# Attention and dense layers in one program: ELU of three chunks inside attention, weights split in the last chunk, b4 by a product, upper parts first

**Trace summary.** The page is one execution under the profiler, slowest core; times in us unless marked ns, Lnnn a source line. Parts: engine busy times, 40 slices in busy tenths (PEclk is TensorE's granted clock), DMA queues, the critical chain, the costliest instruction groups (busy, mean ns, idle before and its releaser), DMA issues. The chain is left out here.

```text
span 834.4 us, 14809 instructions
## 1 busy us (share of the span) xinstructions
PE 687.1 (82%) x5649; PEld 602.2 (72%) x5650; DVE 621.1 (74%) x915; ACT 467.3 (56%) x749; POOL 239.1 (29%) x193
## 2 busy tenths in 40 slices
PE   4999859999999999999999725777864699999600
PEld 3677529999999999999999723655642488888500
DVE  6587978888899889988988595897879834343454
ACT  4654879888888888888888133545363011112000
POOL 1700001122222221122222295542040423232375
PEclk9899959999999999999999957999975599999955
DMA  9120011111011111100000088141113255555497
GB/s 312 59 74 26 0 51 51 53 52 52 29 50 52 52 52 52 52 26 2 2 2 2 3 294 326 50 153 51 50 51 105 64 169 159 170 158 169 147 298 250
DMA packets 37994, 78.66 MB, mean 94 GB/s; under 512 B 4592, under 2 KB 5872, under 8 KB 37904
## 3 DMA queue, kind: packets, MB, share of 16 engines
q1 hardware_dynamic: 32256, 59.24, 20.1%
q0 software_dynamic: 5680, 18.62, 8.7%
HBM read 59.23 MB, written 20.45 MB: 95 GB/s over the span
## 5 line engine op out<-in xcount | busy, mean ns | idle before, releaser
L600 ACT ACTIVATE sg<-p_s,d_bias 128x512 fp8e4<-128x512 f32 x512 | 299.0, 747 | 49.4 <-PE p_s L679 49.4
L698 PE MATMUL p_acc<-uv,sg 128*128 128x195 bf16 x2048 | 258.0, 248 | 2.8 <-DVE sg L613 2.8
L704 PE MATMUL p_acc<-uv,m 128*128 128x195 bf16 x2048 | 257.9, 248 | 0.0
L698 PEld LDWEIGHTS p_acc<-uv,sg 128*128 128x128 fp8e4 x2048 | 181.2, 98 | 7.5 <-DVE sg L613 3.7
L704 PEld LDWEIGHTS p_acc<-uv,m 128*128 128x128 fp8e4 x2048 | 180.5, 98 | 0.5 <-DVE m L618 0.3
L584 POOL TENSOR_TENSOR sums<-sums,scale 128x520 f32<-128x520 f32 x32 | 44.5, 1389 | 354.2 <-DVE sums L629 354.2
L618 DVE TENSOR_TENSOR m<-sg,adj 128x512 uint32<-128x512 uint32 x128 | 102.6, 801 | 4.4
L613 DVE SCALAR_TENSOR_TENSOR sg<-sg,adj 128x512 uint32<-128x512 uint32 x128 | 100.1, 782 | 7.4 <-ACT sg L600 7.3
L629 DVE TENSOR_REDUCE sums<-p_acc 128x130 f32<-128x390 f32 x128 | 72.1, 564 | 42.3 <-PE p_acc L704 33.6
L1270 ACT ACTIVATE xt_hi<-p_t 128x512 fp32r<-128x512 f32 x39 | 23.3, 598 | 119.1 <-PE p_t L1412 119.1
L1355 DVE TENSOR_TENSOR ring<-p_y,eb_bc 128x512 f32<-128x512 f32 x39 | 27.0, 692 | 73.7 <-PE p_y L1426 72.1
(11 more groups left out here) (244 smaller groups left out, 1025.2 us busy)
## 6 DMA issues: line engine op xcount, KB each, us to landing
adj_in<-in_adj_t SPq DMA_DIRECT2D x32, 512.0 KB, 3.6
y_d<-ring SPq DMA_DIRECT2D x39, 256.0 KB, 3.3
ew_raw<-in_expert_w SPq DMA_DIRECT2D x8, 1024.0 KB, 10.4
num<-in_x SPq DMA_DIRECT2D x4, 1024.0 KB, 7.1
xn_d<-num SPq DMA_DIRECT2D x4, 1024.0 KB, 4.6
out_x<-x SPq DMA_DIRECT2D x16, 256.0 KB, 4.2
xs<-in_x SPq DMA_DIRECT2D x3, 1024.0 KB, 10.9
eb_bc<-in_expert_b SPq DMA_DIRECT2D x8, 256.0 KB, 4.8
```

The lines of the kernel that those rows point to most:

```text
L600: act.activation(sg[:, half % RH, g % GH, j, :], p_s[:, n % 2, :], ACT.Sign, bias=d_bias[:, t, h:h + 1], saturate=False).then_inc(sign_don ...
L698: pe.matmul(p_acc[:, i, DXX // 2:DXX], sg[:, ring, g, j, here], uv[:, first + j, h, 1].rearrange("p k d -> p (k d)"), start=(first + j == ...
L704: mm = pe.matmul(p_acc[:, i, 0:DXX // 2], m1[:, ring, g, j, here], uv[:, first + j, h, 0].rearrange("p k d -> p (k d)"), start=False, stop ...
```

**Timings so far.**

| | before |
|---|---|
| median of 3 runs | 836.21 us |
| profiled execution | 836.25 us, span 834.4 us |
| PE busy | 687.1 us (82%) |
| DVE busy | 621.1 us (74%) |
| ACT busy | 467.3 us (56%) |
| POOL busy | 239.1 us (29%) |
| mean granted clock | 0.908 |

**Reference program.**

```python
Wh = einsum('nf,hfd->hnd', layernorm(x), W)
e = leaky_relu(Wh @ a1 [:, :, None] + Wh @ a2 [:, None, :], 0.2)
att = softmax(where(adj > 0, e, -9e15))
enc = concat_heads(elu(att @ Wh))
out = relu(enc @ W1.T + b1)    # 512 -> 256
out = relu(out @ W2.T + b2)    # -> 128
out = relu(out @ W3.T + b3)    # -> 256
x = x + (out @ W4.T + b4)      # -> 512
z = layernorm(x)
p = softmax(maximum(z @ gate_w + gate_b, 1e-4))   # 8 experts
# the two best experts of a row: z @ expert_w[e] + expert_b[e], weighted by
# maximum(p, 0.1) over their sum, and halved
x = x + mix
```

**Change tried.** Both blocks become one, with the tiles of SBUF laid out for it by hand (not shown). For chunks 0 to 2 the fix of empty rows, the division and the ELU are done per tile on VectorE and ScalarE between the heads of the next chunk; the ELU needs one pass less, since it takes the maximum of exp(min(h, 0)) - 1 and h. In the last head the layer weights are split, chunk 0 is turned on TensorE ahead of the last quarter of that head, and its parts are made. The fourth chunk's tiles get theirs during the layers of chunk 0. b4 is a product with a one-row selector of three bfloat16 parts and no longer an addition on GpSimd; x is loaded into x2 itself. ScalarE writes the upper part before the full value, and TensorE waits by the piece. The choice of experts for the first 12 tiles is made in one go after the last layer, and the early expert splits are dealt out anew. The diff, cut to its core:

```diff
-DVE_EARLY = (2, 3, 4)
+DVE_EARLY = (0, 1, 2)
...
+        layers = [("w2", w2, F1, F2), ("w3", w3, F2, F3), ("gate", gate_w, F, E), ("w4", w4, F3, F), ("w1", w1, F, F1)]
...
-            p_acc = ps(st, "p_acc", [P, TC, CH])
-            p_s = ps(st, "p_s", [P, 2, CH])
+            with ExitStack() as lent:
+                p_acc = ps(lent, "p_acc", [P, TC, CH])
+                p_s = ps(lent, "p_s", [P, 2, CH])
+            p_m = ps(st, "p_m", [P, TC, CH])
+            p_t = ps(st, "p_t", [P, KF, CH])
...
+                    sp.wait_ge(conv_done, (NC - 1) * (NT // 2))
+                    sp.dma_start(b4_raw[:], b4.partition_broadcast(96)).then_inc(b4_in, 16)
+                    load_weight("w4")
+                    sp.wait_ge(m1_ready, GH * NHALF * H * (NC - 1))
+                    load_weight("w1")
+                    sp.wait_ge(masks_used, GH * (NHALF * (HEADS - 1) + 1))
+                    for c in range(NC - 1):
+                        load_x(c)
+                    sp.wait_ge(masks_used, GH * NHALF * HEADS)
+                    load_expert(0)
+                    load_x(NC - 1)
+                    load_expert(1)
+                    sp.wait_ge(head_done, HEADS)
+                    for dst, src in ((gb_sb[:], gate_b.partition_broadcast(P)), (tri[:], before.partition_broadcast(P)),
+                                     (prefix_sb[:].rearrange("p a c -> p (a c)"), prefix)):
+                        sp.dma_start(dst, src).then_inc(small_in, 16)
+                    for e in range(2, E):
+                        load_expert(e)
...
+                    for c in range(NC):
+                        if c == NC - 1:
+                            pool.wait_ge(y_cut, 5 * NC)
+                            early_lo(3)
+                        pool.wait_ge(mean_s, TC * (c + 1))
+                        pool.tensor_tensor(rstd2[:], mv2[:, :, 1], eps2[:], ALU.add).then_inc(var_s, 1)
+                        pool.wait_ge(var_s, c + 1)
+                        pool.tensor_tensor(rstd2[:], rstd2[:], half2[:], ALU.pow).then_inc(rstd_s, 1)
+                    pool.wait_ge(xn2_s, NC * TC)
+                    early_lo(4)
...
+                    def relu(c, n):
+                        bank, bias, slot = hidden[n]
+                        act.wait_ge(mm_done, c * LAYERS + n + 1)
+                        act.activation(y_hi[:, slot, :], p_m[:, bank, :], ACT.Relu, bias=bias).then_inc(y_act, 1)
+                        act.activation(y_f[:, slot, :], p_m[:, bank, :], ACT.Relu, bias=bias).then_inc(y_act, 1)
...
+                        c, at = divmod(n - 2, H)
+                        if c >= 1 and at % 2 == 0:
+                            exp((c - 1) * TC + at // 2, e_sb[:])
+                    exp(NT - TC - 1, e_sb[:])
+                    for i, (name, src, k, m_) in enumerate(layers):
+                        act.wait_ge(*raw_in[name])
+                        if name == "w4":
+                            act.wait_ge(b4_s, 5)
+                        act.activation(cut[name][0][:], raw[name][:], ACT.Copy).then_inc(raw_hi, 1)
+                    act.wait_ge(m1_ready, GH * NHALF * HEADS)
+                    enc_hi(0)
...
-                    def mean_where_empty(n):
-
-                        c, i = n // H - 1, n % H
-                        if c < 0 or i >= TC:
-                            return
-                        if i == 0:
-                            dve.wait_ge(head_done, H * (c + 1))
-                            if c:
-                                dve.wait_ge(fixed, TC * c)
-                            dve.tensor_scalar(empty[:], num[:, c * TC:(c + 1) * TC, :, D], 0.0, None, ALU.is_equal).then_inc(empty_s, 1)
-                            dve.wait_ge(empty_s, c + 1)
-                        if c * TC + i:
-                            dve.wait_ge(fixed, c * TC + i)
-                        mine = num[:, c * TC + i]
-                        dve.tensor_tensor(gap[:], colsum[:], empty[:, i, :].unsqueeze(2).broadcast_to([P, H, DX]), ALU.mult).then_inc(gap_s, 1)
-                        dve.wait_ge(gap_s, c * TC + i + 1)
-                        dve.tensor_tensor(mine, mine, gap[:], ALU.add).then_inc(fixed, 1)
...
+                    def fix(t):
+
+                        dve.wait_ge(flag_s, 2 * (t // TC + 1))
+                        dve.scalar_tensor_tensor(num[:, t], colsum[:], empty[:, t % TC:t % TC + 1], num[:, t], ALU.mult, ALU.add).then_inc(fixed, 1)
+                        dve.wait_ge(fixed, t + 1)
+                        if t:
+                            dve.wait_ge(h_out, t)
+                        dve.reciprocal(rden[:], num[:, t, :, D]).then_inc(rden_s, 1)
+
+                    def divide(t, low):
+
+                        mine = spare(t // TC)[:, t % TC, :]
+                        dve.wait_ge(rden_s, t + 1)
+                        dve.tensor_tensor(by_head(mine), num[:, t, :, 0:D], rden[:].unsqueeze(2).broadcast_to([P, H, D]), ALU.mult).then_inc(h_out, 1)
+                        dve.wait_ge(h_out, t + 1)
+                        if t and t < NT - TC:
+                            dve.wait_ge(enc_s, t)
+                        dve.tensor_scalar(low, mine, 0.0, None, ALU.min).then_inc(min_s, 1)
+
+                    def elu(t, low):
+
+                        mine = spare(t // TC)[:, t % TC, :]
+                        dve.wait_ge(exp_s, t + 1)
+                        dve.scalar_tensor_tensor(mine, low, -1.0, mine, ALU.add, ALU.max).then_inc(enc_s, 1)
...
+                        c, h = divmod(n, H)
+                        earlier = (c - 1) * TC + h // 2
                         convert(n)
                         if n + 1 < HEADS:
-                            if n % H == H - 1:
-                                dve.wait_ge(conv_done, (n // H + 1) * (NT // 2))
+                            if h == H - 1 and c + 1 < NC:
+                                dve.wait_ge(conv_done, (c + 1) * (NT // 2))
                             masks(NHALF * (n + 1))
                             masks(NHALF * (n + 1) + 1)
+                        else:
+                            elu(earlier, e_sb[:])
+                            cut_weights()
+                            enc_lo(0)
                         collect(n)
-                        mean_where_empty(n)
+                        if c and h == 0:
+                            flags(c - 1)
+                        if c and h % 2 == 0:
+                            fix(earlier)
+                        if c and h % 2 and n + 1 < HEADS:
+                            elu(earlier, e_sb[:])
                         if n + 1 < HEADS:
                             masks(NHALF * (n + 1) + 2)
                             masks(NHALF * (n + 1) + 3)
+                        if c and h % 2 == 0:
+                            divide(earlier, e_sb[:])
+                        if n in (HEADS - 5, HEADS - 3):
+                            bias_parts((n - HEADS + 5) // 2)
+
+                    flags(NC - 1)
+                    last_divide(0)
+                    last_divide(1)
+                    for c in range(NC + 1):
+                        if c < NC:
+                            hidden_lo(c, 0, 0)
+                        if c:
+                            norm(c - 1)
+                        if c < NC:
+                            hidden_lo(c, 1, 1)
+                        if c:
+                            norm_lo(c - 1)
+                        if c == 0:
+                            last_elu(0)
+                            last_elu(1)
+                            last_divide(2)
+                        if c < NC:
+                            hidden_lo(c, 2, 0)
+                        if c == 0:
+                            last_elu(2)
+                            last_divide(3)
+                        if c < NC:
+                            hidden_lo(c, 3, 1)
+                            hidden_lo(c, 4, 0)
+                        if c == 0:
+                            last_elu(3)
+                        if c + 1 < NC:
+                            enc_lo(c + 1)
+                        if c < NC:
+                            layer_out(c)
+                        if 1 <= c < NC:
+                            early_lo(c - 1)
+                    tiles = slice(0, NT - TC)
+                    dve.wait_ge(small_in, 48)
+                    dve.wait_ge(g_out, NC - 1)
+                    dve.wait_ge(mm_done, LAYERS * NC)
+                    for n, ins in enumerate(choose(dve, tiles, choice_tmp[:, 0, :], choice_tmp[:, 1, :])):
...
+                    def turn_enc(c):
+                        pe.wait_ge(enc_s, (c + 1) * TC)
+                        if c == 0:
+                            pe.wait_ge(sign_done, NT * HEADS)
+                        if c >= 2:
+                            pe.wait_ge(n_lo, (c - 1) * KF)
+                        for f in range(KF):
+                            for i in range(TC):
```

(197 more changed lines are left out.)

622 lines of the change are left out of this document (227 added, 395 removed).

**Forecast.** The prediction took TensorE to bound attention and its waits for VectorE to hold up the dense part; 836 - 16 (start) - 16 (dense part) + 1 (attention) gave 805 us, range 794 to 817.

**After the run.** Faster: a run takes 4.6% less time than it did.

The kernel after takes 796.25 us, the median of 4 runs (795.98 to 802.92), against 836.28 us before (836.08 to 838.32): a ratio of 0.9538, with a 95% interval of 0.9493 to 0.9582. That is 40 us less.

A forecast was written before the change was run, and what follows sets the result against it.

The forecast's parts named there:

- 16 us at the start of the layers: Between attention and layer 1: the row of work is taken apart, layer 1 starts near 482 instead of 498.5 us.
- 16 us within them: Dense part: 28.5 us a chunk before and 25 after, with a shorter chunk 0, gives 16 us.
- 1 us lost in attention: Attention: it pays at most 1 us, as VectorE has 11 us in 100 free and loses the old mean pass.
- the finer hand-overs: Dense part: upper parts first and waits by piece shorten each layer's hand-over; no size of its own given.
- the bias products: Dense part, counted against the gain: 16 bias products, some 4 us in all.
- the slow low parts: Dense part: VectorE forms slowed by GpSimd's large passes; two low parts took 4.64 us, one alone 0.69.
- 28.5 us a chunk before and 25 after: Dense part: estimated time per chunk, which with a shorter chunk 0 gives 16 us.
- 3.7 us for the turn and 3 for the sums: Left between attention and layer 1: the turn of 3.7 us, delaying the last head, and about 3 us of sums.
- a row: Attention's last product to layer 1's first, 23.4 us: division, ELU, weight loads and splits, turn, low parts in sequence.
- the risk that VectorE falls behind: Attention, three chunks: TensorE waits 1.5 us in each of 24 heads; 36 lost, 856 us; slower given 0.03.
- The choice for 12 tiles: After the last layer: about 6 us, but beside the gate, which takes as long.

**Why the prediction was right, and where its sizes were off.**

The forecast was 805 us in a range of 794 to 817, as 16 us at the start of the layers, 16 us within them, and 1 us lost in attention. The kernel takes 796.25 us. The direction and both places were right; both large terms were too small, and attention grew by less than forecast.

**Main cause.** The 40 us are two equal halves. From attention's last product to the layers' first the kernel went from 23.6 us to 3.0, since the ELU of chunk 0 and the loads and splits of the weights are now done while TensorE multiplies in attention. In the layers it went from 117.2 us to 96.3, mostly because GpSimd's large passes are gone, which had held up VectorE, for which TensorE waited: taking only the four that add b4 out of the kernel before shortened its layers from 117.2 to 103.6 us. The remaining 7.3 us have no run of their own: the finer hand-overs give 3 to 5 of them, and the other GpSimd passes, less the cost of the bias products, are what is left.

**VectorE held up by GpSimd.** The forecast put the slow low parts down to GpSimd (VectorE takes them, as `y_lo`, from each layer's output: the part that the upper value leaves over). That is shown: with nine GpSimd passes of 128x2048 put back into the kernel after, for which no engine is seen to wait, it took 839.09 us, 42.8 more; with only the four passes that add b4 taken from the kernel before, it took 825.74 us against 836.14. Twenty low parts take 27.2 us before (1375 ns of mean) and 13.8 after (690 ns); the norm took another 4.3 us more than after, and the min of chunk 1's ELU 4.3 us more than its 1.23 in the kernel without the four passes. These 22 us of slow forms are nearly what VectorE's busy time fell by in the layers (92.6 to 69.4 us), and close to the 20.9 us that the layers gained. The VectorE passes that left the dense part (min, ELU and the choice between the layers) and those that came into it (the last four tiles, the expert splits) cancel to about 1 us. The Trainium skill's page "SBUF — State Buffer", section "Who interferes with whom", says that a VectorE instruction with two inputs in SBUF contends with a GpSimd instruction that reads SBUF, that one in a 2-port performance mode contends with GpSimd as well, and that there the later one is blocked for the whole of the other. The traces agree that VectorE is held up: with the nine passes put back, a low part (two inputs) of 0.69 us took 3.76 us beside a pass of 5.4, and a norm of four tiles, of 1.92 us, took 12.98 beside three of them. Each held norm instruction ended 0.3 us after a pass did; but the low part ended 1.2 us before its pass, so it did not wait for the whole of it. Whether the norm runs in such a mode no row shows.

**The step that was mis-sized in the layers.** The forecast took 28.5 us a chunk before and 25 after. Between the starts of the chunks' first layer products the traces have 34.0, 29.9 and 28.6 us before and 25.1, 22.8 and 25.4 after, and the last chunk takes 24.7 and 22.9: on average 29.3 us before and 24.1 after. The time held up by GpSimd had been named but not summed: the excess of low parts and norm, 13.4 and 4.3 us, could be read in the profile before from the slow and the fast instructions of one shape. The finer hand-overs, named beside it, are worth 3 to 5 us: with the full value first and waits for all low parts the kernel after took 801.54 us.

**The start.** The forecast left 3.7 us for the turn and 3 for the sums, so that the layers start 16 us sooner. The sums left 3.0, as said. The turn was taken at its length of before, when TensorE had idled 12.8 us and the granted clock of that stretch was 0.51, its lower level of 1.2 GHz; inside attention, at 1.00 (2.4 GHz), it took 1.91. That turn and the whole per-tile work lengthened attention by 0.7 us, not by the 4.7 of the forecast (3.7 for the turn and 1 for the rest). These 4 us are most of the difference between the forecast's 15 us net (16 gained at the start, 1 lost in attention) and the measured 19.9 (20.6 and 0.7).

**What the start consisted of.** The forecast counted division, ELU, loads, splits and the turn as a row. They were two ways side by side: with the weights loaded only behind the last head, and all else as after, the kernel took 804.32 us and started its layers 7.1 us later. With the turn and VectorE's splits behind the last head, but the loads early, it took 797.7 us: their place, which the forecast had named as part of the gain, is worth some 1.5 us. And a part of the old 23.6 us was GpSimd again: without its fix of the last chunk beside them, the splits fell from 8.2 to 3.2 us, the layers began 20.0 us after attention's last product, and the kernel before took 831.1 us instead of 836.54.

**Attention.** The forecast was a loss of at most 1 us, with the risk that VectorE falls behind. It went from 89 to 92 busy in 100 and TensorE stayed at 100 in 100: two passes a tile, of 1335 and 908 ns, became five (fix 880, division 684, ELU 681, min 427, reciprocal 203 ns), 2.9 us for 2.2.

**Against it.** The bias products cost 0.22 us a tile (a tile of layer 4 comes every 1.61 us instead of 1.39), 3.5 us in all, as forecast; they bought the b4 pass, worth 10.4 us in the kernel before. The choice for 12 tiles was taken to hide beside the gate: it ends 2.6 us after the scores do (596.1 against 593.5 us), and the stretch behind the last layer grew from 17.4 to 18.6 us.

Two things were not tried, so the ELU's own share of the shorter start stays open: chunk 0's division and ELU alone put back behind attention, and the five other large GpSimd passes taken singly out of the kernel before.

**What to carry to other kernels.**

An engine that nobody waits for can still set the time, by slowing the one that is waited for. Compare the mean of one shape across stages: the same VectorE form at 690 ns in one place and 1375 in another points to a hold-up, and its excess, summed over all instructions, is a term of the forecast by itself where TensorE waits for that engine: 14.2 us of excess taken away shortened the layers by 13.6 here, and 39.0 us put in lengthened them by 40.0. Taking four such passes of 4.67 us off GpSimd brought 10.4 us here, though no engine was seen to wait for them; the products on TensorE that replace them cost 0.22 us a tile, 3.5 in all.

Before a stage with a long start, look for its inputs that do not hang on the stage before it: weights loaded and split under an engine-bound stage gave 7 us here, while the fine placing of the last small pieces gave 1.5.

**What was not expected.**

- Work of GpSimd that is off every path cost nearly its own length: 49.1 us of passes lengthened the kernel by 42.8 us, as they fell on the norm.
- Taking a GpSimd pass away moves the next one up: without the last chunk's fix, an ELU pass went from 2.87 to 5.47 us and gave back half of what the splits had gained.
- A turn of 16 small products in the middle of attention's last head costs 1.91 us, at full clock, and 3.67 in the gap before the layers.
